# A two-layer graph kernel: wide sums, one-operation rows and a split row store in the first layer

## The chip, the core and the metric

The kernel runs on one core of a Trainium2 chip. The metric is the device time of one execution in microseconds, as the median of repeated runs. All rows come from one profiled execution.

## What is computed

`x` is 4096 x 256 and `adj` a sparse symmetric 0/1 matrix of 4096 x 4096 floats with ones on its diagonal. Two graph layers follow one another, each with a residual and a layer norm:

```python
deg = jnp.maximum((adj != 0).astype(jnp.float32).sum(-1), 1.0)
x = layernorm(x + relu((dinv * (adj + I) * dinv @ x + x) @ W + b))       # first layer, dinv = rsqrt(deg)
# second layer
attn_a = sigmoid(concat([adj @ x, x]) @ Wa.T + ba); attn_b = sigmoid(concat([adj @ x, x]) @ Wb.T + bb)
h = x @ W_sa; scores = s_left[:, None] + s_right[None, :]
e = where(adj != 0, exp(-leaky_relu(scores, 0.01)), 0); x_a = (e / (e.sum(1) + 1e-5)) @ h
x_b = adj @ (x @ W_gcnb) + b_gcnb
out = layernorm(x + sigmoid(attn_a * x_a + attn_b * x_b))
```

## The kernel before

**First layer.** `x @ W0` is formed first, as a high and a low part of 256 columns each, side by side in `X`. Then 32 row tiles of 128 rows are run. SP loads a tile's adjacency in four quarters of 512 KB into `raw` (`raw_quarter`, L352). ACT turns each quarter into bytes, `rowb`, and sums the degrees on the way (`to_bytes`, L674). PE turns the bytes as words (`turn`, L1265: eight transposes in two halves), ACT copies these to `adjw` (`copy_words`, L684), which stays in SBUF for the second layer. DVE unpacks a tile in four units into `af0` (`to_float`, L919, instruction L924). PE sums a tile in four units (`sum_unit`, L1275): for each of 32 blocks two matmuls of 256 columns, high part and low part, into the same 256 columns of one PSUM bank (L1284). In `tile` (L1294) PE turns tile m whole, then sums tile m-1.

For tile m-2, DVE then adds up and normalises the row: `combined` (L930: L936 scales the sum and adds the node's own part, L940 applies relu and the residual), `moments` (L943), `normed` (L961: L966 normalises, L970 makes a one-column shift, L972 writes the high part to `x1p`, L975 the low part) and four `dot`s (L951, instruction L955). POOL makes 1/sqrt(variance) between these (`norm_scale`, L555), the degrees (`degrees`, L538), the own part (`own_z`, L562: L571, L575, L578, 256 columns wide) and repairs one column (`fix`, L580). SP stores the row of tile m-5 (`tile_out`, L397) after all four quarters of tile m are issued (`stream`, L408). Two slots of packed adjacency are spilled to memory, 2 MB each in one DMA (`spill`, L403).

The unpacked unit of tile m may be written when PE has summed that unit of tile m-1; so every engine runs its own tile order, one to three tiles apart, held together by semaphores that count tiles.

**Second layer.** Eight blocks of 32 steps; a step is ten matmuls of 512 columns on PE (L1379, L1380, L1395, L1396, L1399), fed by ACT (L768, L772, L781), DVE (L1040) and POOL (L612). While step 0 of the first block starts, DVE still finishes the rows of the last two tiles (L1128 to L1146). The last block ends in a tail of its own for four row tiles (L1194 to L1251 on DVE, L649 to L669 on POOL, L851 to L883 on ACT, L1449 to L1478 on PE).

Of the kernel before, what the change touches and what calls it, by code (L numbers as in the profile page):

```python
# [11 lines left out]
P = 128  # L12
# [20 lines left out]
SHIFT = 1.0 / 15.0  # L33
FOLD = -1.0 / 240.0
TILE0 = 8
AGGR0 = 3
LEAD = 2
XT_SLOTS = 3
TILE1 = 7
# [3 lines left out]
def two_layer_graph_kernel(nc, x, adj, W0, b0, Wsa, asa, Wg, bg, Wa, ba, Wb, bb, out):  # L43
# [17 lines left out]
    with ExitStack() as ctx:  # L61
# [29 lines left out]
        consts = keep("consts", [P, 5], F32)  # L91
# [4 lines left out]
        rstd = keep("rstd", [P, 2], F32)  # L96
        lg = keep("lg", [P, 2, 2], F32)
# [22 lines left out]
        u = keep("u", [P, D], F32)  # L120
# [26 lines left out]
        ones4, _, at = sb("ones4", [P, P], F32, at=at)  # L147
        w4, _, at = sb("w4", [P, TPB, D], F32, at=a_X)
# [79 lines left out]
        s_dots = sem("s_dots")  # L228
        s_x1out = [sem(f"s_x1out{i}") for i in range(2)]
# [21 lines left out]
        s_shift = sem("s_shift")  # L251
        s_foldc = sem("s_foldc")
# [84 lines left out]
        LATE_STEP = 13  # L337
        LATE_TILES = (NG - 2) * PACK
        SL_STEP = 11
# [11 lines left out]
        def _(sp):  # L351
# [51 lines left out]
            def spill(k):  # L403
                sp.wait_ge(s_word, 2 * TPB * (k + 1))
                sp.dma_start(spill_dram[k], adjw[:, slot_of(k), :, :].rearrange("p a n -> p (a n)"))\
# [53 lines left out]
            sp.wait_ge(s_conv, 4 * NT)  # L459
            xs_in(0, 0)  # L460
            sp.wait_ge(s_turn, 2 * NT)
            sp.wait_ge(s_slout, 16)
            sp.dma_start(slB0[:, :], sl_rows(0, TPB)).then_inc(s_slB[0], 16)
            xs_in(1, 1)
            for m in range(NT + 1, NT + 3):
                stream(m, m % TPB)
            xs_in(2, 2)
            stream(NT + 3, 3)
            xs_in(3, 3)
            stream(NT + 4, 0)  # L470
            xs_in(4, 4)
# [42 lines left out]
            res_out(last - 1, TPB - 1)  # L514
            sp.wait_ge(s_step, NT * (NB - 1))
            for t in range(TPB):
                sp.dma_start(xe4[:, t, :], x1_dram[rows_of(last + t, t), :]).then_inc(s_xe4, 16)
            for t in range(TPB):
# [10 lines left out]
        def _(pool):  # L529
            pool.memset(ident[:, :], 0.0).then_inc(s_const, 1)  # L530
            pool.memset(ones[:, :], 1.0).then_inc(s_const, 1)
            for c, v in enumerate((-0.5, -1.0, EPS_NORM, 1.0, 0.0)):
                pool.memset(consts[:, c:c + 1], v).then_inc(s_const, 1)
            pool.wait_ge(s_const, 7)
# [44 lines left out]

            def fix(m, i):  # L580
# [40 lines left out]
            for k in range(NT):  # L621
                low(k, k)
                if k == 5:
                    norm_scale(1, s_c0, TILE0 * (NT - 1) + AGGR0, s_rstd0, NT - 1)
                if k == 9:
# [24 lines left out]
            pool.memset(ones4[:, :], 1.0).then_inc(s_one4, 1)  # L650
# [3 lines left out]
            for t in range(TPB):  # L654
                pool.wait_ge(s_xl4, 1 + t)
                pool.tensor_scalar(xe4[:, t, D:2 * D], xe4[:, t, D:2 * D], 0.5, None, ALU.add).then_inc(s_xl4, 1)
                pool.wait_ge(s_xl4, 2 + t)
                pool.tensor_tensor(xe4[:, t, 0:D], xe4[:, t, 0:D], xe4[:, t, D:2 * D], ALU.add).then_inc(s_x4, 1)
            for t in range(TPB):
                pool.wait_ge(s_mv4, t + 1)  # L660
                pool.tensor_tensor(vr4[:, t:t + 1], mv4[:, t, 1:2], consts[:, 2:3], ALU.add).then_inc(s_vr4, 1)
# [4 lines left out]
                if t < TPB - 1:  # L666
                    pool.wait_ge(s_nv4, t + 1)
                    pool.wait_ge(s_rs4, t + 1)
                    pool.tensor_tensor(nm4[:, t, 1:2], nm4[:, t, 0:1], rs4[:, t:t + 1], ALU.mult).then_inc(s_nm4, 1)  # L669

        @block.scalar
        def _(act):
# [22 lines left out]

            def z_high(q):
# [4 lines left out]
            def tile(m, t, prev):  # L701
# [16 lines left out]
            for q in range(NQ):  # L718
# [8 lines left out]
                if q in (11, 12):  # L727
                    copy_words(0, slot_of(0), 0, q - 11)
            for s in range(SPILL + 1):
                if s == SPILL:  # L730
                    act.wait_ge(s_prep, 9)
                for t in range(2 if s == 0 else 0, TPB):
                    tile(s * TPB + t, t, slot_of(s - 1 if t == 0 else s))
# [5 lines left out]
            def chunk_tiles(s):  # L739
                for t in range(TPB):  # L740
                    tile(s * TPB + t, t, slot_of(s - 1 if t == 0 else s))

            act.wait_ge(s_spill, 16 * SPILL)
            chunk_tiles(SPILL + 1)
            for t in range(TPB):
                tile((SPILL + 2) * TPB + t, t, slot_of(SPILL + (1 if t == 0 else 2)))
                if t == 1:
                    sl_copy(0, TPB, bank[6])
            with act.Fori(SPILL + 3, NB - 1) as s:
# [39 lines left out]
            for k in range(NT):  # L789
                step(k, slB0[:, :], 0, k, True)  # L790
                if k == SL_STEP + 4:
# [715 lines left out]
```

## Time and profile before

| what | value |
|---|---|
| median of 3 runs | 963.02 us (961.89 to 963.09) |
| the profiled execution | 956.34 us, of which the span from first to last instruction is 954.5 us |
| PE / DVE / ACT / POOL busy in the span | 99% / 72% / 70% / 60% |
| granted TensorE clock | 0.997 of full speed |

The shares are means over two layers with different limits, so the first layer has to be read from windows of its own. A matmul's duration is longer than its share of the engine's time, since matmuls are pipelined: how often one starts is what counts.

### The profile page before, as it was taken

The numbers are of one execution on the slowest core, as the hardware profiler recorded it, in microseconds if no ns is written. First come the engines' busy times: TensorE is split into PE (matmuls) and PEld (weight loads), VectorE is DVE, ScalarE is ACT, GpSimd is POOL, SyncE is SP. The second block draws the span as 40 slices with busy tenths as digits, with TensorE's granted clock in tenths as the row PEclk, the third lists the DMA queues.
The fourth block names the chain that finished last, engine by engine and source line by source line (L and its number), as shares of the span: only waits on it lengthen the run. The fifth ranks groups of instructions, "written<-read, shape, count | busy, mean of one in ns | idle before, by whom it ended". The sixth has DMA issues, their size and how long they took to land.

```text
span 954.5 us, 19791 instructions
## 1 busy us (share of the span) xinstructions
PE 944.2 (99%) x5554; PEld 838.7 (88%) x5554; DVE 691.5 (72%) x1387; ACT 667.6 (70%) x1233; POOL 571.0 (60%) x767
## 2 busy tenths in 40 slices
PE   9999999999999999999999999999999999999996
PEld 9999999999999788888888888888888888888885
DVE  5788888889888743577577667757757766875774
ACT  6876566666562787867867877777787786677773
POOL 0366667767775665565565555656565665665665
PEclk9999999999999999999999999999999999999998
DMA  9899998888884245434363433333343342434322
GB/s 319 242 314 375 365 330 285 288 288 300 295 285 141 67 160 186 189 139 154 117 231 112 140 123 115 143 108 142 113 146 118 108 161 99 154 104 148 121 93 72
DMA packets 54060, 176.42 MB, mean 185 GB/s; under 512 B 6370, under 2 KB 20482, under 8 KB 45186
## 3 DMA queue, kind: packets, MB, share of 16 engines
q1 hardware_dynamic: 54018, 175.94, 53.6%
q8 instruction: 16, 0.26, 0.1%
q14 instruction: 26, 0.21, 0.1%
HBM read 159.12 MB, written 16.79 MB: 184 GB/s over the span
## 4 chain that ended last, share of the span: by engine, by line
PE 97%; DVE 2%; ACT 0%; issue 0%; POOL 0%; POOLq 0%; DVEq 0%; ACTq 0%
PE bank L1284 25%; PE bank L1395 12%; PE bank L1399 12%; PE bank L1396 12%; PE bank L1380 12%; PE bank L1379 12%; PE bank L1413 4%; PE bank L1272 3%; PE bank L1326 2%; PE bank L1311 1%; PE bank L1258 0%; PE bank L1452 0%; DVE st L1224 0%; DVE w L1215 0%; PE bank L1429 0%
## 5 line engine op out<-in xcount | busy, mean ns | idle before, releaser
L612 POOL TENSOR_TENSOR elo<-em,ehi 128x512 fp32r<-128x512 f32 x256 | 338.6, 1323 | 249.4 <-ACT ehi L781 249.4
L1040 DVE SCALAR_TENSOR_TENSOR em<-bank,qsr,af 128x512 f32<-128x512 f32 x256 | 191.1, 749 | 180.6 <-ACT bank L772 175.8
L1284 PE MATMUL bank<-X,af 128*128 128x256 f32 x2048 | 253.1, 284 | 0.0
L1284 PEld LDWEIGHTS bank<-X,af 128*128 128x128 f32 x2048 | 247.4, 192 | 0.0
L768 ACT ACTIVATE af<-adjw 128x512 fp32r (+1 forms) x256 | 161.3, 630 | 100.3 <-PE bank L1380 89.6
L1395 PE MATMUL bank<-ehi,xs 128*128 128x512 f32 x512 | 199.5, 390 | 1.1 <-ACT ehi L781 1.1
L1379 PE MATMUL bank<-af,xs 128*128 128x512 f32 x512 | 199.8, 390 | 0.0
L1380 PE MATMUL bank<-af,xs 128*128 128x512 f32 x512 | 199.5, 390 | 0.0
L1396 PE MATMUL bank<-ehi,xs 128*128 128x512 f32 x512 | 199.4, 389 | 0.0
L772 ACT ACTIVATE bank<-slB,nsr 128x512 f32 (+1 forms) x256 | 173.1, 676 | 5.8 <-DVE em L1040 5.8
L781 ACT CAST ehi<-em 128x512 fp32r<-128x512 f32 x256 | 155.3, 607 | 6.7 <-DVE em L1040 6.7
L1399 PE MATMUL bank<-elo,xs 128*128 128x512 f32 x512 | 157.7, 389 | 0.0
L681 ACT ACTIVATE rowb<-raw 128x1024 uint8<-128x1024 f32 x128 | 134.7, 1055 | 21.4 <-DMA raw<-in_adj_dram 14.9
L1395 PEld LDWEIGHTS bank<-ehi,xs 128*128 128x128 f32 x512 | 96.1, 188 | 22.0 <-ACT ehi L781 1.6
L1399 PEld LDWEIGHTS bank<-elo,xs 128*128 128x128 f32 x512 | 96.0, 188 | 20.5 <-POOL elo L612 0.4
L1396 PEld LDWEIGHTS bank<-ehi,xs 128*128 128x128 f32 x512 | 96.1, 188 | 20.3
L1379 PEld LDWEIGHTS bank<-af,xs 128*128 128x128 f32 x512 | 96.1, 188 | 19.9 <-DVE otA_lo L1050 1.1
L1380 PEld LDWEIGHTS bank<-af,xs 128*128 128x128 f32 x512 | 96.1, 188 | 18.5
L924 DVE TENSOR_SCALAR af<-adjw 128x1024 fp32r (+1 forms) x128 | 89.4, 698 | 22.7 <-PE bank L1284 16.8
L687 ACT COPY adjw<-bank 128x512 f32<-128x512 f32 (+1 forms) x64 | 37.0, 580 | 74.5 <-PE bank L1272 74.5
L955 DVE SCALAR_TENSOR_TENSOR bank<-u,VB 128x256 f32<-128x256 f32 x128 | 54.5, 445 | 0.0
L560 POOL TENSOR_TENSOR rstd<-vare,consts 128x1 f32<-128x1 f32 x60 | 44.1, 735 | 4.7
(145 smaller groups left out, 1061.9 us busy)
## 6 DMA issues: line engine op xcount, KB each, us to landing
raw<-in_adj_dram SPq DMA_DIRECT2D x128, 512.0 KB, 5.5
xs<-x_parts SPq DMA_DIRECT2D x64, 1024.0 KB, 4.9
x_parts<-x1p SPq DMA_DIRECT2D x32, 256.0 KB, 5.6
xe<-x_parts SPq DMA_DIRECT2D x32, 256.0 KB, 3.9
xres<-in_x_dram SPq DMA_DIRECT2D x32, 128.0 KB, 5.4
adj_spill<-adjw SPq DMA_DIRECT2D x2, 2048.0 KB, 10.6
adjw<-adj_spill SPq DMA_DIRECT2D x2, 2048.0 KB, 9.3
X_in<-in_x_dram SPq DMA_DIRECT2D x7, 512.0 KB, 10.0
```

The lines of the kernel that those rows point to most:

```text
L612: pool.tensor_tensor(elo[:, k % EH_SLOTS, :], em[:, k % EM_SLOTS, :], ehi[:, k % EH_SLOTS, :].bitcast(F32), ALU.subtract).then_inc(s_elo, 1)
L681: act.activation(rowb[:, t % 2, q * QUARTER:(q + 1) * QUARTER], raw[:, q, :], ACT.Copy, bias=ZERO, accum_out=degq[:, t % 2, q:q + 1]).then ...
L768: act.activation(af[:, k % AF_SLOTS, :], chunk, ACT.Copy, bias=-ZERO).then_inc(s_af, 1)
L772: act.activation(e1x[0 if first else k % 2][:, :], sl, ACT.Exp, bias=nsr[:, T * PACK + b:T * PACK + b + 1], scale=SLOPE - 1.0).then_inc(s_ ...
L781: act.copy(ehi[:, (k - 1) % EH_SLOTS, :], em[:, (k - 1) % EM_SLOTS, :]).then_inc(s_ehi, 1)
L1040: dve.scalar_tensor_tensor(out=em[:, k % EM_SLOTS, :], in0=e1x[0 if first else k % 2][:, :], scalar=qsr[:, col:col + 1], in1=af[:, k % AF_ ...
L1284: ins = pe.matmul(bank[i][:, 0:D], af0[:, unit, j * P:(j + 1) * P], X[:, unit * JU + j, part * D:(part + 1) * D], start=(unit == 0 and j = ...
L1379: pe.matmul(accA[c][:, :], hi[c], a, start=(k == 0), stop=False, skip_group_check=True)
L1380: ins = pe.matmul(accA[c][:, :], lo[c], a, start=False, stop=(k == NT - 1), skip_group_check=True)
L1395: pe.matmul(accE[c][:, :], hi[c], eh, start=(k == 0), stop=False, skip_group_check=True)
L1396: pe.matmul(accE[c][:, :], lo[c], eh, start=False, stop=False, skip_group_check=True)
L1399: ins = pe.matmul(accE[c][:, :], hi[c], el, start=False, stop=(k == NT - 1), skip_group_check=True)
```

## The change

The diff changes the following; names are those of the code.

- PE: one matmul of 512 columns (high and low part together) in place of two of 256; the two halves of `turn` are issued ahead of units 0 and 2 instead of both ahead of unit 0.
- DVE: `combined` adds the bank's two halves in two operations; a row is one operation, `u * rstd + shift` (`row`); high part to ACT (`row_high`), low part one subtraction a tile later (`row_low`); the last two dots of a row come a tile later with it. `u` is doubled. Once ahead of the loop the dot vectors are corrected (`fold_vectors`, with four sums on ACT).
- POOL: `norm_shift` makes `rstd` and the shift (two operations more, one column each) and comes first in its tile, `fix` is one tile later, then `degrees` and `own_z`.
- ACT: `copy_words` of tile m lies between the byte conversions of tile m+1, with `row_high` ahead of the last quarter.
- SP: the store of a row and the load of `xres` are issued between the third and the fourth quarter; a spill is four DMAs of 512 KB, one a tile.
- The step from the first to the second layer: DVE's order, ACT's `row_high`, SP's order of `xs`; some late tables three steps later.
- The tail: the bias product as one 2-row fp32r matmul, gates for two tiles at a time, the residual of three tiles on POOL, other orders.

```diff
-TILE0 = 8
+TILE0 = 4
@@ SP
             def stream(m, t):
                 if there(m):
-                    raw_in(m, t)
+                    for q in range(3):
+                        raw_quarter(m, t, q)
                 if there(m - 5):
                     tile_out(m - 5, (t - 5) % TPB)
                 if there(m - 1):
                     tile_in(m - 1, (t - 1) % 4)
+                if there(m):
+                    raw_quarter(m, t, 3)
                 for k in range(SPILL):
-                    if isinstance(m, int) and m == TPB * (k + 1) + 2:
-                        spill(k)
+                    for piece in range(PIECES):
+                        if isinstance(m, int) and m == TPB * (k + 1) + 2 + piece:
+                            spill(k, piece)
@@ POOL
+            def norm_shift(m, i):
+                pool.wait_ge(s_c0, TILE0 * m + AGGR0)
+                pool.tensor_scalar(shift[:, i:i + 1], mv[:, i, 0:1], MEAN, u[:, i, ONES:ONES + 1], ALU.mult, ALU.add)\
+                    .then_inc(s_shift, 1)
+                norm_scale(i, s_c0, TILE0 * m + AGGR0, s_rstd0, m)
+                pool.wait_ge(s_shift, 2 * m + 1)
+                pool.wait_ge(s_rstd0, 2 * m + 2)
+                pool.tensor_scalar(shift[:, i:i + 1], shift[:, i:i + 1], rstd[:, i:i + 1], SHIFT, ALU.mult, ALU.mult)\
+                    .then_inc(s_shift, 1)
             def tile(m, t):
+                if there(m - 2):
+                    norm_shift(m - 2, t % 2)
+                if there(m - 3):
+                    fix(m - 3, (t - 3) % 2)
                 if there(m):
                     degrees(m, t)
-                if there(m - 2):
-                    norm_scale(t % 2, s_c0, TILE0 * (m - 2) + AGGR0, s_rstd0, m - 2)
-                if there(m):
                     own_z(m, t)
-                if there(m - 2):
-                    fix(m - 2, t % 2)
@@ ACT
+            def row_high(m, i):
+                act.wait_ge(s_c0, TILE0 * m + 4)
+                after(act, s_x1out[i], 8 * (m - i))
+                act.copy(x1p[:, i, 0:D], u[:, i, :]).then_inc(s_x1h, 1)
                 if there(m):
-                    to_bytes(m, t, 0)
-                    to_bytes(m, t, 1)
-                copy_words(m - 1, prev, (t - 1) % TPB, 0)
+                    copy_words(m, slot, t, 0)
+                if there(m + 1):
+                    to_bytes(m + 1, (t + 1) % TPB, 0)
+                    to_bytes(m + 1, (t + 1) % TPB, 1)
                 if there(m):
-                    to_bytes(m, t, 2)
-                    to_bytes(m, t, 3)
-                copy_words(m - 1, prev, (t - 1) % TPB, 1)
+                    copy_words(m, slot, t, 1)
+                if there(m + 1):
+                    to_bytes(m + 1, (t + 1) % TPB, 2)
+                if there(m - 2) and not (isinstance(m, int) and m == NT):
+                    row_high(m - 2, t % 2)
+                if there(m + 1):
+                    to_bytes(m + 1, (t + 1) % TPB, 3)
@@ DVE
+                dve.scalar_tensor_tensor(out=ui, in0=sums[:, D:2 * D], scalar=rdeg[:, t, 0:1], in1=own,
+                                         op0=ALU.mult, op1=ALU.add).then_inc(s_pl, 1)
+                dve.wait_ge(s_pl, 2 * m + 1)
+                dve.scalar_tensor_tensor(out=ui, in0=sums[:, 0:D], scalar=rdeg[:, t, 0:1], in1=ui,
+                                         op0=ALU.mult, op1=ALU.add).then_inc(s_pl, 1)
...
+            def row(m, t):
+                dve.wait_ge(s_shift, 2 * m + 2)
+                dve.tensor_scalar(u[:, i, :], u[:, i, :], rstd[:, i:i + 1], shift[:, i:i + 1], ALU.mult, ALU.add)\
+                    .then_inc(s_c0, 1)
+            def row_low(m, t):
+                dve.wait_ge(s_x1h, m + 1)
+                dve.tensor_tensor(x1p[:, i, D:2 * D], u[:, i, :], x1p[:, i, 0:D].bitcast(F32), ALU.subtract)\
+                    .then_inc(s_x1, 1)
             def tile(m, slot, t):
                 if there(m - 2):
-                    combined(m - 2, e)
+                    combined(m - 2, (t - 2) % TPB)
+                    moments(m - 2, (t - 2) % TPB)
                 to_float(m, slot, t, 0)
-                if there(m - 2):
-                    moments(m - 2, e)
+                if there(m - 3):
+                    row_end(m - 3, (t - 3) % TPB)        # row_low, dot 2, dot 3
                 to_float(m, slot, t, 1)
                 if there(m - 2):
-                    normed(m - 2, e)
+                    normed(m - 2, (t - 2) % TPB)         # row, dot 0, dot 1
                 to_float(m, slot, t, 2)
-                if there(m - 2):
-                    dot(m - 2, e, 2)
-                    dot(m - 2, e, 3)
                 to_float(m, slot, t, 3)
@@ PE
-                    for part in range(2):
-                        ins = pe.matmul(bank[i][:, 0:D], af0[:, unit, j * P:(j + 1) * P],
-                                        X[:, unit * JU + j, part * D:(part + 1) * D],
+                    ins = pe.matmul(bank[i][:, :], af0[:, unit, j * P:(j + 1) * P], X[:, unit * JU + j, :],
...
-                if there(m):
-                    for h in range(2):
-                        turn(m, i, h)
                 for unit in range(UNITS):
+                    if there(m) and unit % 2 == 0:
+                        turn(m, i, unit // 2)
                     sum_unit(m - 1, (i - 1) % 2, unit)
@@ the tail
-                pe.matmul(qA_last[t][:, 0:D], ones4[0:1, :], bgB[0:1, :], start=False, stop=True,
+                pe.matmul(qA_last[t][:, 0:D], onesr[0:2, :], bias[0:2, :], start=False, stop=True,
```

## Rows read from the trace of the kernel before

**Rows 1.** The page, busy time by engine over the span.
```profile
PE 944.2 (99%) x5554; PEld 838.7 (88%) x5554; DVE 691.5 (72%) x1387; ACT 667.6 (70%) x1233; POOL 571.0 (60%) x767
```
**Rows 2.** Windows: busy us (instructions) of each engine, PE clock, DMA share, GB/s.
```profile
80.00:120.00 40.00, 40.00 (x339) 40.00 (x338) 35.34 (x97) 26.64 (x49) 26.47 (x56) 1.00 0.98 361
80.00:280.00 200.00, 200.00 (x1688) 199.98 (x1687) 176.99 (x472) 126.12 (x237) 140.74 (x281) 1.00 0.91 310
```
**Rows 3.** Timeline of PE, one whole tile: start us, us, instruction, count.
```profile
47.30 1.04 PE L1272 MATMUL bank<-ident,rowb 128*128 128x128 f32 x8
48.09 7.92 PE L1284 MATMUL bank<-X,af 128*128 128x256 f32 x64
55.84 1.04 PE L1272 MATMUL bank<-ident,rowb 128*128 128x128 f32 x8
```
**Rows 4.** Timeline of PE, one step of the second layer, ten matmuls.
```profile
500.99 0.39 PE L1379 MATMUL bank<-af,xs 128*128 128x512 f32 x1
...
503.25 0.28 PE L1413 MATMUL bank<-Wsa_sb_hi,otE_hi 128*128 128x258 f32 x1
```
**Rows 5.** DVE's groups, 80 to 280 us: busy us, mean ns, idle before.
```profile
L924 DVE TENSOR_SCALAR af<-adjw 128x1024 fp32r (+1 forms) x94 | 65.0, 691 | 13.7 <-PE bank L1284 12.2 <-ACT adjw L687 0.6
L975 DVE SCALAR_TENSOR_TENSOR x1p<-u,row_sb,x1p 128x256 fp32r<-128x256 f32 x24 | 22.3, 928 | 0.0
L966 DVE TENSOR_SCALAR u<-u,mv,rstd 128x256 f32<-128x256 f32 x23 | 15.5, 675 | 1.7
L972 DVE TENSOR_SCALAR x1p<-u,row_sb 128x256 fp32r<-128x256 f32 x24 | 12.1, 503 | 1.1 <-DVE row_sb L970 0.2
L936 DVE SCALAR_TENSOR_TENSOR u<-bank,rdeg,pre 128x256 f32<-128x256 f32 x23 | 10.8, 472 | 0.0
L940 DVE SCALAR_TENSOR_TENSOR u<-u,xres 128x256 f32<-128x256 f32 x23 | 9.8, 425 | 1.8
L970 DVE TENSOR_SCALAR row_sb<-u 128x1 f32<-128x1 f32 x23 | 3.5, 154 | 1.2
```
**Rows 6.** POOL's groups, 80 to 280 us.
```profile
L560 POOL TENSOR_TENSOR rstd<-vare,consts 128x1 f32<-128x1 f32 x23 | 21.2, 921 | 1.8
L551 POOL TENSOR_SCALAR degs<-degs 128x1 f32<-128x1 f32 x23 | 8.4, 365 | 4.8 <-POOL degs L549 4.8
```
**Rows 7.** Waits, 80 to 280 us: who waited for whom, total us, times, longest.
```profile
POOL vare L558 <- DVE mv L949: 24.0, 23, 1.5
POOL xones L585 <- DVE x1p L975: 12.9, 24, 0.9
```
**Rows 8.** Timeline, POOL and DVE: a busy tile, then the quiet last one.
```profile
208.41 0.99 POOL L578 TENSOR_TENSOR pre<-pre,b0B 128x256 f32<-128x256 f32 x1
...
208.73 0.95 DVE L975 SCALAR_TENSOR_TENSOR x1p<-u,row_sb,x1p 128x256 fp32r<-128x256 f32 x1
...
308.80 0.41 DVE L966 TENSOR_SCALAR u<-u,mv,rstd 128x256 f32<-128x256 f32 x1 [0.94 <-POOL rstd L560]
...
310.12 0.48 DVE L975 SCALAR_TENSOR_TENSOR x1p<-u,row_sb,x1p 128x256 fp32r<-128x256 f32 x1
```
**Rows 9.** Timeline of PE, the second layer's steps 0 and 1.
```profile
311.47 0.40 PE L1379 MATMUL bank<-af,xs 128*128 128x512 f32 x1
...
313.69 0.50 PE L1395 MATMUL bank<-ehi,xs 128*128 128x512 f32 x1 [1.12 <-ACT ehi L781]
...
315.64 0.40 PE L1379 MATMUL bank<-af,xs 128*128 128x512 f32 x1
```
**Rows 10.** The chain that ended last, in its tail: start us, us, what.
```profile
938.54 0.62 PE bank L1459 x2
...
940.08 0.64 PE bank L1459 x2
...
941.28 0.64 DVE gc L1200
```
**Rows 11.** The page's DMA issues: count, KB each, median us to landing.
```profile
raw<-in_adj_dram SPq DMA_DIRECT2D x128, 512.0 KB, 5.5
```

More of the change, by code:

```diff
@@ L38 @@
 XT_SLOTS = 3
+PIECES = 4
 TILE1 = 7
@@ L463, in _ @@
             sp.dma_start(slB0[:, :], sl_rows(0, TPB)).then_inc(s_slB[0], 16)
+            sp.wait_ge(s_conv, 4 * NT)
+            xs_in(0, 0)
             xs_in(1, 1)
-            for m in range(NT + 1, NT + 3):
-                stream(m, m % TPB)
+            stream(NT + 1, 1)
             xs_in(2, 2)
+            stream(NT + 2, 2)
             stream(NT + 3, 3)
             xs_in(3, 3)
+            xs_in(4, 4)
             stream(NT + 4, 0)
-            xs_in(4, 4)
             xs_in(5, 5)
@@ L517, in _ @@
                 sp.dma_start(xe4[:, t, :], x1_dram[rows_of(last + t, t), :]).then_inc(s_xe4, 16)
+            res_out(last - 1, TPB - 1)
             for t in range(TPB):
@@ L622, in _ @@
                 low(k, k)
+                if k == 3:
+                    fix(NT - 2, 0)
                 if k == 5:
-                    norm_scale(1, s_c0, TILE0 * (NT - 1) + AGGR0, s_rstd0, NT - 1)
-                if k == 9:
+                    norm_shift(NT - 1, 1)
+                if k == 14:
                     fix(NT - 1, 1)
@@ L728, in _ @@
                     copy_words(0, slot_of(0), 0, q - 11)
+            act.wait_ge(s_prep, 9)
+            act.wait_ge(s_vb, 16 * 5)
+            for v in range(4):
+                after(act, s_vsum, v - 1)
+                act.activation(junk[:, v % 2, :], VB[:, v, :], ACT.Copy, accum_out=vfold[:, 0, v:v + 1])\
+                    .then_inc(s_vsum, 1)
             for s in range(SPILL + 1):
[L730 to L733, printed above, removed]
+                for t in range(1 if s == 0 else 0, TPB):
+                    tile(s * TPB + t, t, slot_of(s))
             def sl_copy(half, n, turned_sl):
@@ L790, in _ @@
                 step(k, slB0[:, :], 0, k, True)
+                if k == 1:
+                    row_high(NT - 2, 0)
+                if k == 10:
+                    row_high(NT - 1, 1)
                 if k == SL_STEP + 4:
@@ L953, in dot @@
                 if v >= 2:
-                    dve.wait_ge(s_c0, m * TILE0 + 4 + v)
+                    dve.wait_ge(s_dot, 3 * m + v - 1)
+                elif v == 0:
+                    after(dve, s_dot, 3 * m)
+                else:
+                    after(dve, s_dots, m)
                 dve.scalar_tensor_tensor(
-                    out=junk[:, v % 2, :], in0=u[:, :], scalar=1.0, in1=VB[:, v, :],
+                    out=junk[:, v % 2, :], in0=u[:, t % 2, :], scalar=1.0, in1=VB[:, v, :],
@@ new lines, in fold_vectors @@
+            def fold_vectors():
+                dve.wait_ge(s_vsum, 4)
+                dve.scalar_tensor_tensor(out=vfold[:, 1, :], in0=VB[:, :, ONES], scalar=MEAN, in1=vfold[:, 0, :],
+                                         op0=ALU.mult, op1=ALU.add).then_inc(s_vfold, 1)
+                dve.wait_ge(s_vfold, 1)
+                dve.tensor_scalar(vfold[:, 0, :], vfold[:, 1, :], FOLD, None, ALU.mult).then_inc(s_vfold, 1)
+                dve.wait_ge(s_vfold, 2)
+                for v in range(4):
+                    dve.tensor_scalar(VB[:, v, :], VB[:, v, :], vfold[:, 0, v:v + 1], None, ALU.add)\
+                        .then_inc(s_vfold, 1)
+                dve.wait_ge(s_vfold, 6)
+                dve.memset(VB[:, :, ONES], 0.0).then_inc(s_vfold, 1)
+                dve.wait_ge(s_vfold, 7)
@@ L1130, in _ @@
             moments(NT - 2, a)
-            normed(NT - 2, a)
-            dot(NT - 2, a, 2)
-            dot(NT - 2, a, 3)
+            row_end(NT - 3, b - 2)
             dve.wait_ge(s_tabe, len(EARLY))
             step(0, 0, True)
+            row(NT - 2, a)
+            dot(NT - 2, a, 0)
+            dot(NT - 2, a, 1)
+            combined(NT - 1, b)
             step(1, 1, True)
-            combined(NT - 1, b)
             for k in range(2, NT):
                 step(k, k, True)
+                if k == 2:
+                    row_end(NT - 2, a)
                 if k == 4:
@@ L1282, in sum_unit @@
                 for j in range(JU):
-                    for part in range(2):
-                        ins = pe.matmul(bank[i][:, 0:D], af0[:, unit, j * P:(j + 1) * P],
-                                        X[:, unit * JU + j, part * D:(part + 1) * D],
-                                        start=(unit == 0 and j == 0 and part == 0),
-                                        stop=(unit == UNITS - 1 and j == JU - 1 and part == 1))
+                    ins = pe.matmul(bank[i][:, :], af0[:, unit, j * P:(j + 1) * P], X[:, unit * JU + j, :],
+                                    start=(unit == 0 and j == 0), stop=(unit == UNITS - 1 and j == JU - 1))
                 ins.then_inc(s_mm, 1)
```

167 lines of the change are left out of this document (93 added, 74 removed).

## The prediction, written before the changed kernel ran

> **What bounds the kernel now.** I read the page first: PE is busy 99% of the span [rows 1]. That alone says little, since matmuls overlap, so I went to a window that holds only the first layer's steady run. From 80 to 280 us PE and its weight loads have no gap at all, DVE is busy 177.0 of 200 us, POOL 140.7, ACT 126.1, DMA 0.91 [rows 2]. The idle times say the same from the other side: DVE waits for PE every tile, POOL for DVE, and no wait of PE stands among them [rows 5, 7]. So a tile's time there is PE's: from one tile's transposes to the next 55.84 - 47.30 = 8.54 us [rows 3]. In the second layer PE is the bound too, at one matmul of 512 columns every (503.25 - 500.99) / 10 = 0.226 us [rows 4]; the steady steps are not changed. The third place is the tail, where the chain runs through single operations [rows 10].
>
> **The sums.** The 64 matmuls of a tile start every (7.92 - 0.28) / 63 = 0.121 us, 0.28 us being the drain of the last one: call it 0.120, since with 64 x 0.120 = 7.68 us there is 0.86 us left of the 8.54 for the eight transposes, 0.108 each, and they start 0.79 us ahead of the first sum [rows 3]. A matmul of 512 columns with weights of its own, in the same type, costs 0.226 us [rows 4]. A tile after the change is 32 x 0.226 = 7.23 plus the same 0.86, that is 8.09 to 8.12 us (0.226 or 0.227); I take 8.12, a gain of 0.42 us. Over 32 tiles that is 13.4 us, if PE stays the bound. The transposes cost the same in two groups of four: each still takes its slot. The wait of the second half lies in mid tile now; ahead of it ACT has had half a tile more.
>
> The Trainium skill, "TensorE: Matmul & The Clock Gate", section "Back-to-back issue gap", prices a matmul at N/2.4 plus 2.5 ns. By that 64 narrow ones would take 7.0 us and 32 wide ones 6.9, a gain of 0.08 us a tile and 2.6 us in all. The rows do not agree: 0.120 and 0.226 us lie 13 ns above the streaming time of their columns, and it is this fixed part that is saved 32 times a tile.
>
> **DVE.** It must stay below 8.12 us a tile. Now it is busy 177.0 / 200 x 8.54 = 7.56 us, with 0.52 us of waiting for PE (12.2 us over 23.4 tiles) [rows 2, 5]. Out go L975, L966, L972 and L970: 0.928 + 0.675 + 0.503 + 0.154 = 2.26 us. In come a second half-sum, 0.472 as L936; a row, 0.41 as the undisturbed L966 or 0.675 as the usual one; a low part, 0.425 as L940 or 0.928 as L975 [rows 5, 8]. That is 1.31 to 2.08, so 6.61 to 7.38 us busy, and with the 0.47 us of its other gaps 7.1 to 7.85. It stays under PE at both ends. A new wait is that of the row for POOL's shift; behind it stand two dots and the last two unpackings, for which PE waits only some two units later.
>
> **POOL** is the narrow place. It is busy 6.01 us a tile and waits (24.0 + 12.9) / 23 = 1.6 us for DVE [rows 2, 7], so its own loop takes 8.54 - 1.6 = 6.94 us. `norm_shift` adds two one-column operations. The nearest row is L551, 0.365 mean, after a gap of 0.2 (4.8 / 23) [rows 6]: 2 x 0.57 = 1.13, which makes 8.07 us. Below, with operations of 0.154 us as the one-column L970 on DVE and no gap, 7.25; above, with each held up by an unpacking of 0.69 in front of it, 9.4 [rows 5]. I take 8.07: just under 8.12. Now `norm_shift` waits for DVE's moments with `fix`, `degrees` and `own_z` queued behind; a loop that just fits hides that wait.
>
> What makes this uncertain is seen in one row pair: L975 starts at 208.73, while POOL's L578 runs to 209.40, and takes 0.95 us; with POOL idle the same operation takes 0.48, and L966 0.41 instead of 0.675 [rows 8, 5]. The two engines hold each other up. The Trainium skill, "SBUF — State Buffer", section "SBUF: two separate sides", has this as an exclusive lock of a shared port pair, taken by a two-port or two-input DVE operation against POOL for a whole instruction; the rows agree. It speaks against the change, which puts a chain of four POOL operations behind the moments, exactly where DVE issues an unpacking, a two-input subtraction and two dots.
>
> **ACT** gains `row_high`, a copy of 256 columns that has no row of its own. Its bounds are nothing and the 0.99 us of POOL's L578 [rows 8]; I take 0.5, as L972 of that width on DVE [rows 5]. Now 126.1 / 200 x 8.54 = 5.4 us a tile, then 5.9, at most 6.4, of 8.12 [rows 2]. It now waits for DVE's row ahead of the fourth quarter's conversion; the transposes that need that quarter come half a tile later.
>
> **DMA and SP.** A tile moves four quarters of 512 KB [rows 11], a store of 256 KB and a load of 128 KB: 2.49 MB, at 8.12 us 307 GB/s. The stretch at 0.98 share moved 361 [rows 2], so it fits. In the eight tiles with a spill quarter it is 3.01 MB, 371 GB/s: up to 8.35 - 8.12 = 0.23 us a tile, 1.9 us, if the lead of the loads is used up; I take nothing, since loads run some tiles ahead. The store of a row now stands ahead of the fourth quarter on SP; it waits for POOL's `fix`, but the fourth quarter must wait for its conversion anyway. A quarter lands after 5.5 us and its slot comes round every 8.12, which leaves 1.5 us for conversion and issue: enough, without much to spare.
>
> **Before the loop** ACT gets four sums over 256 columns and DVE eight operations on the dot vectors, at most as wide. Eight of 0.43 us (L940) are 3.4 us [rows 5]. They lie under PE's sum of tile 0, as long as that of rows 3, by whose end one unpacked unit of tile 1 must be there: nothing; 3.4 us if that cover is gone.
>
> **Between the layers** PE's step 0 starts at 311.47 and step 1 at 315.64, 4.17 us for ten matmuls that need 2.26: 1.9 us lost, as the first `em` waits behind DVE's last rows [rows 9]. Now step 0 comes ahead of the row on DVE, so its part goes; step 1 still waits for the last tile's sum, then three operations (0.47, 0.47, 0.43), `em`, and ACT and POOL behind it. What is late next is step 1, by some 0.9. Gain 1.0 us (0 to 1.9).
>
> **The tail.** Two bias products (0.62 and 0.64) ahead of the second tile's logits shrink to a slot of 0.12 each: 1.0 us. The second gate operation of 0.64 goes, since two tiles share one. Three residuals, of 0.425 each like L940, leave DVE's chain for POOL [rows 5, 10]. Together 1.6 to 2.9; POOL's additions of 256 columns, up to 0.99 us [rows 8], are slower than DVE's, so I take 2.0.
>
> **The sum:** 13.4 + 1.0 + 2.0 = 16.4 us. The profiled execution of 956.34 us would become 939.9, its span 938.1. The median of the timed runs is 963.02, 6.7 us above the profiled one; I take the same gain from it: 946.6 us.
>
> **Rivals.**
> (a) *POOL and DVE set the pace.* Holding each other up, POOL's loop comes to 8.2 to 8.5 us. For: 8.07 against 8.12 is no margin. Against: both engines have waiting of 0.5 and 1.6 us a tile, which goes first [rows 5, 7]. At 8.35 the sums give 0.19 x 32 = 6.1, in all 9.1: 954 us (949 to 959).
> (b) *Slower.* Place: POOL between DVE's moments and the row. If both new operations and the existing two each wait out an unpacking or a dot, 2 x 0.69 + 2 x 0.43 = 2.2 us [rows 5], and up to half of it is in L560's 0.921 already [rows 6], POOL's loop is 8.07 + 1.1 = 9.2 or more, and DVE waits for it every tile. From 8.54 + 3.0 / 32 = 8.63 us a tile on the kernel is slower; at 9.0 it is 0.46 x 32 - 3.0 = 12 us slower: 975 (965 to 985).
> (c) *The wide sum buys nothing:* columns alone count, 2 x 0.120 = 0.240 us for a wide matmul. Against: it is 0.226 in the second layer [rows 4], where every matmul has weights of its own too. Then 3.0 us are left: 960 us. The Trainium skill's rule ("TensorE: Matmul & The Clock Gate", "Back-to-back issue gap") comes out beside this rival: by it 2.6 + 3.0 = 5.6 us, 957.4.
>
> **How the numbers follow.** Forecast 0.72, (a) 0.15, (b) 0.07, (c) 0.06. The forecast's own range is 943.5 to 950: between-layer gain up to 1.9 and tail up to 2.9 below, spill and prologue losses above. With (a) and most of (c) the range is 943 to 958. A measurement here tells 0.2%, 1.9 us, from no change. Faster 0.89: all but (b) and slow ends; same 0.04; slower 0.07.
>
> **What would show it.** The distance of a tile's first transposes: 8.1 us says forecast, 8.2 to 8.5 (a), over 8.6 (b). Idle time of PE in front of the sums, with DVE's unpacking as its releaser, and DVE's row waiting for POOL's shift, say (a) or (b); none says PE still bounds. A wide matmul at 0.226 us against 0.240 tells (c). Step 1 of the second layer starting within 3.3 us of step 0 shows the gain between the layers, and a second bias product that starts a microsecond sooner after the first tile's weights that of the tail. The prediction is wrong in its main term if PE is not gapless from 80 to 280 us.

## The result and the profile after

| | before | after |
|---|---|---|
| median of four runs on one chip | 963.06 us (961.89 to 963.71) | 951.70 us (951.62 to 951.91) |
| the profiled execution (its span) | 956.34 us (954.5) | 951.65 us (949.9) |

The ratio on record is 0.9885, with a 95% interval of 0.987 to 0.990: by the medians the changed kernel is 11.4 us (1.2%) faster, against 16.4 us forecast. The two profiled executions lie only 4.7 us apart. Where each comes from is told below.

The page and the windows of the changed kernel, to be read beside [rows 1] and [rows 2]; the two short windows run from one tile's moments (the mean and variance of its rows, taken on DVE) to the next one's:

```profile
span 949.9 us, 17879 instructions
...
PE 936.3 (99%) x4526; PEld 781.2 (82%) x4526; DVE 687.5 (72%) x1355; ACT 680.3 (72%) x1271; POOL 601.3 (63%) x839
```

```profile
core 0: us, PE busy (x) PEld busy (x) DVE busy (x) ACT busy (x) POOL busy (x), PEclk, DMA share, GB/s
80.00:280.00 200.00, 199.54 (x968) 163.28 (x967) 172.59 (x447) 136.16 (x263) 164.41 (x329) 1.00 0.92 315
...
108.20:116.45 8.25, 8.25 (x42) 6.80 (x41) 7.31 (x19) 5.88 (x12) 6.87 (x15) 1.00 0.97 364
...
201.37:210.00 8.63, 8.63 (x44) 7.10 (x43) 7.41 (x19) 5.74 (x12) 7.00 (x15) 1.00 0.88 279
```

POOL went from 140.7 to 164.4 us, DVE from 177.0 to 172.6. Up to tile 10 the moments follow each other every 8.24 us, PE's pace; from tile 11, where DVE and POOL enter their loops, every 8.53 to 8.63, with 0.1 us more of busy time on either engine and longer gaps. PE's timeline shows the two paces:

```profile
204.01 0.60 PE L1367 MATMUL bank<-ident,rowb 128*128 128x128 f32 x4
204.36 3.92 PE L1378 MATMUL bank<-X,af 128*128 128x512 f32 x16
208.12 0.60 PE L1367 MATMUL bank<-ident,rowb 128*128 128x128 f32 x4
...
275.37 0.66 PE L1367 MATMUL bank<-ident,rowb 128*128 128x128 f32 x4
...
284.00 0.66 PE L1367 MATMUL bank<-ident,rowb 128*128 128x128 f32 x4 [0.20 <-ACT rowb L734]
```

At 204 us PE does half a tile in 4.11 us, 8.244 a tile; at 275 a tile takes 8.63. In between DVE falls behind PE: from the start of a tile's transposes to the moments taken meanwhile the distance (the lag) is 3.24 us at tile 9, 5.62 at tile 18, 7.5 at tile 27. Then the lead of the buffers is used up and PE goes at DVE's pace. The waits name where DVE stands, to be read beside [rows 7]:

```profile
ACT x1p L753 <- DVE u L1042: 34.7, 23, 2.0
ACT rowb L734 <- POOL rdeg L570: 21.3, 24, 1.1
DVE u L1042 <- POOL row_sb L607: 12.4, 23, 0.5
```

POOL's waits for DVE, 24.0 and 12.9 us before, are down to one of 0.2; DVE's row waits for POOL in every tile, 0.54 us. The two form a ring: DVE's moments feed POOL, POOL's shift (`row_sb` in the profile) feeds DVE's row, and the row stands ahead of the next moments. One tile of it, DVE's rows first (start us, us; L1022 takes the moments, L994 unpacks, L1042 is the row), then POOL's addition of the bias (L595) and its four operations between moments and row:

```profile
201.37 0.18 DVE L1022 BATCH_NORM_AGGREGATE mv<-stats 128x2 f32<-128x6 f32 x1 [0.15 <-DVE stats L1019]
201.74 0.87 DVE L994 TENSOR_SCALAR af<-adjw 128x1024 fp32r x1 [0.18 <-issue]
...
204.81 0.42 DVE L1042 TENSOR_SCALAR u<-u,rstd,row_sb 128x256 f32<-128x256 f32 x1 [0.54 <-POOL row_sb L607]
...
210.00 0.18 DVE L1022 BATCH_NORM_AGGREGATE mv<-stats 128x2 f32<-128x6 f32 x1 [0.15 <-DVE stats L1019]
```

```profile
201.32 0.74 POOL L595 TENSOR_TENSOR pre<-pre,b0B 128x256 f32<-128x256 f32 x1
202.17 0.82 POOL L601 TENSOR_SCALAR row_sb<-mv,u 128x1 f32<-128x1 f32 x1
203.07 0.25 POOL L575 TENSOR_TENSOR vare<-mv,consts 128x1 f32<-128x1 f32 x1
203.40 0.91 POOL L577 TENSOR_TENSOR rstd<-vare,consts 128x1 f32<-128x1 f32 x1
204.51 0.27 POOL L607 TENSOR_SCALAR row_sb<-row_sb,rstd 128x1 f32<-128x1 f32 x1 [0.20 <-POOL rstd L577]
```

From moments to row it is 3.44 us, from the row to the next moments 5.19. POOL itself waits for nobody: it takes up the moments 0.62 us after their end, 0.11 us behind its own addition. Over twelve tiles its loop is 8.56 us, 7.00 busy and 1.56 in gaps between its own operations.

Behind the first layer, PE of the changed kernel and two rows of the kernel before (the first matmul of step 5, and the first of the tail):

```profile
304.91 0.39 PE L1470 MATMUL bank<-af,xs 128*128 128x512 f32 x1
...
307.77 0.50 PE L1486 MATMUL bank<-ehi,xs 128*128 128x512 f32 x1 [1.79 <-ACT ehi L849]
...
309.18 0.50 PE L1486 MATMUL bank<-ehi,xs 128*128 128x512 f32 x1 [0.68 <-DVE u L1009]
...
321.22 0.39 PE L1470 MATMUL bank<-af,xs 128*128 128x512 f32 x1
...
934.34 0.36 PE L1543 MATMUL bank<-Wg_sb_hi,otA_hi 128*128 128x258 f32 x1 [0.33 <-DVE otA_lo L1145]
```

```profile
324.73 0.39 PE L1379 MATMUL bank<-af,xs 128*128 128x512 f32 x1
...
937.58 0.36 PE L1452 MATMUL bank<-Wg_sb_hi,otA_hi 128*128 128x258 f32 x1 [0.33 <-DVE otA_lo L1050]
```

With [rows 9] the 4.6 us between the two spans divide so:

| stretch | before | after | gain |
|---|---|---|---|
| start to step 0 | 311.47 | 304.91 | 6.56 |
| step 0 to step 5 | 13.26 | 16.31 | -3.05 |
| step 5 to the tail's first matmul | 612.85 | 613.12 | -0.27 |
| from there to the end | 16.92 | 15.56 | 1.36 |

### The profile page after: what moved, and what is told of

Same layout as the page of the kernel before. It is cut to its first block, busy times and chain, and to the rows that moved or that the text cites. A ratio compares the mean times of both kernels' runs of the same rounds, so it can differ in the third digit from the quotient of the medians.

```text
span 949.9 us, 17879 instructions
## 1 busy us (share of the span) xinstructions
PE 936.3 (99%) x4526; PEld 781.2 (82%) x4526; DVE 687.5 (72%) x1355; ACT 680.3 (72%) x1271; POOL 601.3 (63%) x839
## 4 chain that ended last, share of the span: by engine, by line
PE 64%; POOL 1%; issue 1%; DVE 0%; ACT 0%; POOLq 0%; ACTq 0%
PE bank L1490 12%; PE bank L1471 12%; PE bank L1470 12%; PE bank L1487 12%; PE bank L1486 12%; PE bank L1504 4%; PE bank L1543 1%; POOL elo L641 0%; PE bank L1520 0%; DVE otA_lo L1145 0%; PE bank L1550 0%; POOL rs L710 0%; POOL r L702 0%; ACT otA_hi L886 0%; POOLq L63 0%
## 5 line engine op out<-in xcount | busy, mean ns | idle before, releaser
L1378 PE MATMUL bank<-X,af 128*128 128x512 f32 x1024 | 251.2, 397 | 0.4 <-DVE af L994 0.4
L1378 PEld LDWEIGHTS bank<-X,af 128*128 128x128 f32 x1024 | 187.5, 188 | 39.2 <-DVE af L994 1.2
L994 DVE TENSOR_SCALAR af<-adjw 128x1024 fp32r (+1 forms) x128 | 94.3, 751 | 5.0 <-issue 3.1
L753 ACT CAST x1p<-u 128x256 fp32r<-128x256 f32 x32 | 13.0, 406 | 46.8 <-DVE u L1042 46.8
```

The costliest lines, as they stand in the source:

```text
L1378: ins = pe.matmul(bank[i][:, :], af0[:, unit, j * P:(j + 1) * P], X[:, unit * JU + j, :], start=(unit == 0 and j == 0), stop=(unit == UNIT ...
```

## The experiments

The theory was first: POOL's loop of 8.53 us sets the pace. Rivals: DVE's own work does; PE's pace is all there is. Diffs are shortened to what they do. The runs were taken on several chips; the kernel before beside them had medians of 961.89 to 962.54 us. The table has every run; "pace" is the mean distance of the moments that lie between 150 and 250 us, "to row" the mean from moments to row there, "0 to 5" PE's time from step 0 to step 5.

| kernel | median us | PE's tile | pace | to row | step 0 | 0 to 5 |
|---|---|---|---|---|---|---|
| changed | 951.70 | 8.24, later 8.5 | 8.56 | 3.44 | 304.91 | 16.31 |
| pool_minus2 | 945.85 | 8.24 | 8.24 | 2.63 | 301.94 | 13.32 |
| dve_minus | 944.58 | 8.24 | 8.25 | 3.31 | 301.84 | 12.47 |
| narrow | 955.49 | 8.55 | 8.54 | 3.40 | 311.90 | 12.98 |
| pool_unrolled | 947.10 | 8.24 | 8.34 | 3.39 | 301.88 | 14.67 |
| shift_on_dve | 946.24 | 8.24 | 8.24 | 2.85 | 302.02 | 13.64 |
| scale_on_act | 1006.92 | 10.4 | 10.45 | | | |
| scale_on_act_early | 951.80 | 8.24, later 8.4 | 8.38 | 3.25 | 304.36 | 16.80 |
| turn_together | 943.42 | 8.15 | 8.19 | 2.84 | 299.46 | 13.56 |
| spread | 945.35 | 8.24 | | | 301.94 | 12.82 |
| together_spread | 942.26 | 8.15 | | | 299.23 | 12.80 |

### The kernel before once more

> The kernel before, unchanged, for a second profile. Its first profiled execution took 956.3 us, its timed runs 961.9 to 963.7. If that one profile was an execution of its own kind, the new one takes about 963 us and the place of the 6.7 us can be read by setting the two traces side by side; if it is 956 again, profiling this kernel takes time out of it, and the changed kernel (951.65 profiled, 951.7 timed) does not have whatever is taken out.

The profiled execution took 961.8 us. In this comparison 10 of 29 executions of the kernel before took 956 to 957 us and 19 took 961.7 to 964.1: there are two ways in which it runs. Its waits from 40 to 325 us (the first profile has 1.2 us in 2 waits there), then a window and PE's timeline between the layers:

```profile
DVE u L966 <- POOL rstd L560: 19.8, 31, 0.9
```

```profile
315.00:320.00 5.00, 1.84 (x5) 1.41 (x6) 3.75 (x12) 3.12 (x6) 1.94 (x4) 0.82 0.01 2
```

```profile
318.16 0.75 PE L1395 MATMUL bank<-ehi,xs 128*128 128x512 f32 x1 [3.94 <-ACT ehi L781]
318.71 0.63 PE L1396 MATMUL bank<-ehi,xs 128*128 128x512 f32 x1
319.14 0.63 PE L1395 MATMUL bank<-ehi,xs 128*128 128x512 f32 x1
```

In the longer way DVE waits for POOL in every tile, POOL for the moments (19.5 us in 23 waits from 80 to 280 us), and the moments follow every 8.70 us from tile 9 on, against PE's 8.55; DVE's lag grows from 4.6 to 7.75 us. Step 0 comes 1.65 us later (313.12), PE then waits 3.94 us, and behind that the granted clock is 0.82: these matmuls start 0.43 us apart, as at the lower level of 1.2 GHz, in place of 0.23. The span is 5.5 us longer than the first profile's, 1.65 up to step 0 and 3.9 in the five steps behind it. So most of the 6.7 us comes of a ring of DVE and POOL that the kernel before closes, by their times, in 19 of 29 executions. The four timed runs in the result are all of this longer way; against the shorter one the change gains some 5 us.

### Two operations less on POOL, or shorter dots on DVE

The first leaves the shift out, so that the mean stays in the row; the second takes each dot over 32 of its 256 columns.

```diff
-  tensor_scalar(shift, mv[0], MEAN, u[ONES]); norm_scale(...); tensor_scalar(shift, shift, rstd, SHIFT)
+  norm_scale(...)                                                                  # pool_minus2
-  scalar_tensor_tensor(out=junk, in0=u, scalar=1.0, in1=VB[v], ...)
+  scalar_tensor_tensor(out=junk[0:32], in0=u[0:32], scalar=1.0, in1=VB[v][0:32], ...)   # dve_minus
```

> The changed kernel without the two one-column operations that norm_shift adds on POOL; the row is scaled and a constant added, so the mean is not taken out of it. Theory (POOL's loop of 8.53 us a tile sets the pace, PE could do 8.24): POOL loses between 0.56 and 1.4 us a tile and comes below 8.24; PE has no wait in the sums through tile 31, its tile is 8.24 throughout, the lag of 3 to 4 us behind PE at the end of the layer is gone, and the time is 946.5 to 949.5 us. Rival (DVE's instructions set the pace): DVE does the same work as before, the tile stays at 8.5 from tile 26 on and the time at 951 to 952. Rival (the 8.24 of PE is all there is to it, the lag costs nothing): 949.5 to 951.7.

> The changed kernel with the four dots of a row over 32 of its 256 columns: DVE loses about 4 x 0.22 = 0.9 us a tile, the gates and the attention terms come out of a part of the row. Theory (POOL): POOL's operations are the same and so is its loop, 8.5 us a tile; the time is 950.5 to 952. Rival (DVE): with 0.9 us less the loop comes below 8.24, the sums are without a wait, and the time is 946.5 to 949.5. If POOL is only slow because DVE's dots hold it up, its operations get shorter in this run and the time is between.

The first did what the theory said, 945.85 us. The second did not: POOL has the same operations and yet the tile takes 8.25 us, the kernel 944.58. One of its tiles, to be read beside the one from 201.37 us above, and its waits:

```profile
198.77:207.04 8.27, 8.27 (x42) 6.82 (x41) 6.30 (x20) 5.89 (x12) 6.64 (x15) 1.00 0.88 293
```

```profile
DVE u L1042 <- POOL row_sb L607: 21.7, 24, 0.9
...
DVE af L994 <- PE bank L1378: 11.5, 25, 0.9
```

DVE still waits for the row, longer than before, and still keeps up. POOL's 15 operations take 6.64 us in this tile, 7.00 in the other (6.69 and 7.00 in the mean of twelve, with 1.56 of gaps in both): with DVE's dots shorter, POOL is held up less, the third case of the expectation, though the time went all the way to PE's pace. So POOL's loop has no length of its own; DVE's operations are part of it. Both runs shorten that loop and the ring (moments, POOL's four operations, row, two dots, two unpackings, three additions, moments) at once: the limit is the pair, and shortening it on either side opens it. Which of the two holds first is told below, by the multiplication on ACT.

### Narrow sums again

```diff
-  matmul(bank[:, 0:512], af0_j, X[j, 0:512])
+  for half in range(2): matmul(bank[:, 0:256], af0_j, X[j, half * 256:(half + 1) * 256])
```

> The changed kernel with 64 matmuls of 256 columns into one half of the bank, as before, and one half-sum; all else changed. The forecast (PE alone bounds) would have the tile go from 8.24 to 8.55 us and the time to 951.7 + 32 x 0.3 = 961 us. The theory that POOL's loop of 8.53 already sets the pace has less to lose: PE and POOL then run at the same 8.55, the lag at the end of the layer is not built up, and the time is 956 to 958.5.

955.49 us (one of ten executions took 965, which stays unexplained), below the range of the theory. PE alone:

```profile
201.66 0.60 PE L1364 MATMUL bank<-ident,rowb 128*128 128x128 f32 x4
202.01 4.08 PE L1376 MATMUL bank<-X,af 128*128 128x256 f32 x32
205.93 0.60 PE L1364 MATMUL bank<-ident,rowb 128*128 128x128 f32 x4
```

Half a tile is 4.27 us, against 4.12 with wide sums: the wide sum gains 0.30 us a tile, 9.7 us over 32, of which 7.0 arrive at step 0 and 3.8 are left at the end. With narrow sums (and one half-sum less on DVE) the pair at 8.54 us is no limit, and the first five steps take 12.98 us. The theory put too much on it by half a microsecond; the forecast's 961 is out.

### The ring opened without leaving work out

```diff
-  with pool.Fori(SPILL + 1, NB) as s: for t in range(4): tile(4 * s + t, t)
+  for m in range(12, 32): tile(m, m % 4)                                           # pool_unrolled
   # shift_on_dve: both operations on DVE, the first behind an unpacking, the second behind row_end
-  dve.tensor_scalar(u, u, rstd, shift, mult, add)
+  dve.tensor_scalar(u, u, shift, rstd, add, mult)
```

> The changed kernel with POOL's tiles 12 to 31 written out one by one in place of a loop over groups of four; every instruction is there, only the addresses and the values waited for are constants. In the profile of the changed kernel the moments follow each other every 8.24 us up to tile 10, while POOL's tiles are written out, and every 8.55 from tile 11, where the loops begin; POOL is busy for 6.87 and 7.00 us a tile in the two, but its additions of the own row start 0.38 instead of 0.14 us after the degrees. Theory (the loop's bookkeeping on POOL is what puts the pair of DVE and POOL above PE's 8.24): the tile stays at 8.24 through tile 31, PE waits for nothing in the sums, the time is 945.5 to 948. Rival (the two engines hold each other up whatever the bookkeeping; tiles 4 to 10 only lived on a start with much slack): no change, 951 to 952.

> The changed kernel with norm_shift's two one-column operations moved from POOL to DVE (one after the first unpacking, one after the row before's dots), and the row written as (u + shift) x rstd. The whole computation is there. Theory (the pair is held up by POOL's chain): POOL loses at least 0.56 us a tile, DVE gains 2 x 0.154 and some waiting, 0.4 us of the 1.0 it has; the loop is below 8.24 and the time 945.5 to 948.5. Rival (DVE is the narrow one; the run with shorter dots gained 7.1 us, the one with two fewer operations on POOL 5.9): DVE's tile becomes 8.8 to 9 us and the time 955 to 962.

947.10 and 946.24 us, both inside the range of the theory. Written out, POOL's tile brings the pace from 8.56 to 8.34: the loop's bookkeeping is 0.2 of the 0.3 us, and the pair stays 0.1 us over PE's pace, with a lag that grows from 3.0 to 4.7 us and does not use up the buffers' lead by the last tile. With the shift on DVE the row comes 2.85 us behind the moments in the mean, 0.6 sooner, and waits for POOL no more:

```profile
207.08 0.18 DVE L1014 BATCH_NORM_AGGREGATE mv<-stats 128x2 f32<-128x6 f32 x1 [0.16 <-DVE stats L1011]
...
210.01 0.42 DVE L1035 TENSOR_SCALAR u<-u,row_sb,rstd 128x256 f32<-128x256 f32 x1
```

POOL waits for DVE (17.2 us in 19 waits) and DVE for PE (13.5 in 22) again, as in [rows 7]; DVE's two operations take 0.20 and 0.14 us. The rival, DVE too narrow, is out: DVE has two operations more than in the changed kernel and keeps PE's pace.

### The multiplication on ACT

```diff
-  pool: z = hi + lo;  z = z * (rdeg + 1);  pre = z + b0
+  pool, tile m: z = hi + lo      act: z = z * (rdeg + 1)      pool, end of tile m + 1: pre = z + b0
```

> The changed kernel with the multiplication of the own row by the degree (0.48 us on POOL and a gap of 0.28) moved to ACT, and the addition of the bias put off to POOL's next tile. The whole computation is there. Theory: POOL loses 0.5 to 0.76 us a tile and the loop comes below 8.24; ACT gains 0.4 us and has 2.5 to spare; 945.5 to 948.5. Rival: POOL now waits for ACT, which stands behind PE's turned words, and the tile is 8.5 or more: 951 to 956.

1006.92 us, a miss by 60. POOL's L596 adds the bias, DVE's L1017 uses it; POOL's rows, then DVE's:

```profile
210.01 0.73 POOL L596 TENSOR_TENSOR pre<-pre,b0B 128x256 f32<-128x256 f32 x1
213.40 1.02 POOL L602 TENSOR_SCALAR row_sb<-mv,u 128x1 f32<-128x1 f32 x1 [2.66 <-DVE mv L1033]
```

```profile
210.84 0.48 DVE L1017 SCALAR_TENSOR_TENSOR u<-bank,rdeg,pre 128x256 f32<-128x256 f32 x1 [2.41 <-PE bank L1389]
...
213.00 0.18 DVE L1033 BATCH_NORM_AGGREGATE mv<-stats 128x2 f32<-128x6 f32 x1 [0.16 <-DVE stats L1030]
```

DVE starts 0.1 us behind POOL's addition and POOL 0.2 behind DVE's moments: with the addition at the end of its tile, all of POOL's tile has come into the ring, which now takes 10.45 us. (The line blames PE for DVE's wait; POOL's addition came last.) Moved ahead of the degrees:

> The run before with the multiplication on ACT took 1007 us. There the bias was added at the end of POOL's next tile, so that DVE's sum had to wait for the whole of that tile, and POOL's next tile for DVE's moments: a ring of POOL's 7.8 us and DVE's 2.6. Here the bias is added ahead of the degrees, everything else as there. Theory of the ring: it is open again, DVE's sum finds its input 4 us early, and the time is 945.5 to 949 us, as ACT's copy takes 0.4 us of the 2.5 that it has to spare. Rival (ACT's multiplication itself, behind PE's turned words and ahead of the conversions, is what cost 55 us): the time stays above 990.

951.80 us: the theory of the wider ring holds (55 us are back), the rest of the expectation fails. POOL is busy 158.3 us from 80 to 280 in place of 164.4 and now waits for the moments (15.6 us in 24 waits), but the ring itself is hardly shorter:

```profile
202.31 0.18 DVE L1033 BATCH_NORM_AGGREGATE mv<-stats 128x2 f32<-128x6 f32 x1 [0.15 <-DVE stats L1030]
...
205.58 0.41 DVE L1053 TENSOR_SCALAR u<-u,rstd,row_sb 128x256 f32<-128x256 f32 x1 [0.55 <-POOL row_sb L608]
...
210.65 0.18 DVE L1033 BATCH_NORM_AGGREGATE mv<-stats 128x2 f32<-128x6 f32 x1 [0.15 <-DVE stats L1030]
```

3.27 + 5.07 = 8.34 us. Here each engine waits for the other (DVE for the row 12.5 us in 23 waits), so this is the ring alone, at 8.38 us in the mean. That answers the first theory: in the changed kernel POOL's loop holds first, and costs 0.2 us a tile (8.56 against 8.38); behind it stands the ring, 0.14 us over PE's 8.24. The division is rough: in dve_minus and narrow too POOL hardly waits for the moments (0.2 and 2.6 us from 80 to 280), and yet its loop has PE's pace, so a hold-up can stand in for a wait. In time it is worth nothing: step 0 comes 0.55 us sooner, the five steps behind it take 0.49 longer.

### The kernel before, written out

The edit is that of pool_unrolled, in the kernel before.

> The kernel before with POOL's tiles written out in place of its loop. The kernel before takes 956 to 957 us in some executions and 962 to 964 in others; in a profile of the longer kind the moments follow each other every 8.55 us up to tile 9 and every 8.70 from there on, so that DVE falls 3 us behind PE, in the shorter kind every 8.55 throughout. Theory (POOL's bookkeeping in the loop decides, as in the changed kernel): all executions take 955.5 to 957.5. Rival (the order in which DVE and POOL got into step at the start decides): both kinds are there as before, median 961 to 963.

Both ways are still there (956.5 to 962.1, median 960.8); the longer one has a pace of 8.64 us in place of 8.70. The bookkeeping adds to the ring of the kernel before but is not what closes it. What decides at the start which way an execution takes stays open.

### The last two microseconds

On the kernel with the shift on DVE:

```diff
-  if unit % 2 == 0: turn(m, i, unit // 2)
+  if unit == 0: turn(m, i, 0); turn(m, i, 1)                    # turn_together
-  k == 2: row_end    k == 4: moments    k == 7: row, dots    k == 12: row_end
+  one operation a step: k == 3 row_low, 4 dot, 5 dot, 6 moments, ... 14 dot, 15 dot   # spread
```

> The kernel with the shift on DVE (946.2 us, PE without a wait in the sums, 8.244 us a tile) with both halves of a tile's transposes ahead of its first sums, as the kernel before had them. The forecast had 8.12 us a tile: 32 x 0.2267 + 8 x 0.1085. In the trace the first nine or so matmuls behind each group of four transposes start every 0.230 to 0.236 us and the later ones every 0.2267, which makes 0.06 us for each group. Theory (the excess comes with each change from transposes to sums): one change less a tile, 8.18 us, 944 to 944.6. Rival (it comes with the place in the tile, where DVE and ACT read and write): 8.24 and 946 to 946.5, or more, as ACT must have all four quarters converted earlier.

> The kernel with the shift on DVE (946.2 us), with DVE's work on the last two rows moved within the first steps of the second layer: one operation a step from step 3 to 15 instead of three at step 2, three at step 7 and three at step 12. In the former PE loses 2.3 us in steps 0 to 4 against 4 x 2.265: step 2's product waits behind a low part of 1.49 us and a dot of 1.51, each held up by POOL's low part of 1.29 us, and step 4's behind the moments. Theory (it is this queue on DVE that PE waits for): 1.3 to 2.0 us come back, 944.2 to 945. Rival (the pipeline of ACT, DVE, ACT and POOL has to fill in any case): 945.8 to 946.5.

> The shift on DVE, both halves of the transposes together, and DVE's work on the last two rows spread over steps 3 to 15: the three edits that gained 5.5, 2.8 and 0.9 us. The whole computation is there. If they are independent (the sums, the change between transposes and sums, DVE's queue in the first steps), the time is 943.4 - 0.9 = 942.5 us. If the shorter sums leave DVE further behind at the end of the layer, so that the first steps are filled by its work in any order, it stays at 943.4 or above.

943.42, 945.35 and 942.26 us; the last is what the sum of the two said, the fastest kernel of the study and 2.1% below the 962.04 of the kernel before beside it. PE with the halves together:

```profile
112.70 1.03 PE L1382 MATMUL bank<-ident,rowb 128*128 128x128 f32 x8
113.49 7.52 PE L1393 MATMUL bank<-X,af 128*128 128x512 f32 x32
120.84 1.03 PE L1382 MATMUL bank<-ident,rowb 128*128 128x128 f32 x8
```

8.15 us a tile, 0.09 less. With two groups some nine matmuls behind each group start mostly 0.229 to 0.236 us apart; here it is two, then 0.2267. Spread gained 0.9 us, less than the 1.3 expected, and the expectation had the wrong step: step 4 is now on time (2.27 us behind step 3 in place of 3.09), but step 2 is as late as it was (3.57 us behind step 1). Its delay comes from step 1's product, which stands behind the last tile's additions, and not from the rows. What had held step 4, in the kernel with the shift on DVE (L1059 is the low part, L1024 a dot, L633 POOL's low part in the second layer):

```profile
306.11 1.29 POOL L633 TENSOR_TENSOR elo<-em,ehi 128x512 fp32r<-128x512 f32 x1 [2.29 <-ACT ehi L841]
306.19 1.49 DVE L1059 TENSOR_TENSOR x1p<-u,x1p 128x256 fp32r<-128x256 f32 x1
...
307.76 1.40 POOL L633 TENSOR_TENSOR elo<-em,ehi 128x512 fp32r<-128x512 f32 x1 [0.36 <-ACT ehi L841]
...
307.95 1.51 DVE L1024 SCALAR_TENSOR_TENSOR bank<-u,VB 128x256 f32<-128x256 f32 x1
```

## Why the prediction was right, and where it was not

The sign and the range (943 to 958) hold, the forecast's mechanism does not. That PE stays the bound (0.72) is true to tile 25; what came is rival (a), DVE and POOL at 8.2 to 8.5 us, for which 954 (949 to 959) was worked out. By its own test, "wrong in its main term if PE is not gapless from 80 to 280 us", it was wrong: 199.54 of 200, with 0.46 us just begun to be lost.

- **The sums**, 13.4 forecast, 6.56 measured. The missing 6.8 us are 2.9 for the pair of POOL and DVE (step 0 at 304.91 against 302.02 with the shift on DVE), 2.6 for the split transposes (302.02 against 299.46), and 1.4 left, of which 8.15 us in place of 8.12 makes 1.0. The failed step about PE is "The transposes cost the same in two groups of four". Of the wide sum, 0.42 us a tile was forecast; with the groups as they stand it is 0.30, with the halves together 0.40 (8.55 to 8.15). The formula of the Trainium skill ("TensorE: Matmul & The Clock Gate", "Back-to-back issue gap"), which the page gives for an isolated matmul, comes to 0.08 us as an estimate, and no run here agrees with it. Rival (c) is out: a wide matmul is at 0.2267 us once the transposes are past.
- **POOL.** 8.07 us was set against 8.12, and "a loop that just fits hides that wait". This is the step that failed: the loop came to 8.56 us without a wait for another engine in it. The two operations took 0.82 + 0.27 and 0.3 of gaps, 1.4 us in place of 1.13; the other 0.2 us is not traced to single operations. The prediction also summed each engine's own loop, and so missed the ring over both, which at 8.38 us would have passed 8.12 too.
- **DVE** at 7.3 to 7.4 us a tile lies in the forecast 6.6 to 7.4; "it stays under PE at both ends" left out 0.54 us for the row: with its gaps DVE's tile is 8.02 us, above the 7.85 forecast, and 8.56 with that wait. **ACT**'s `row_high` was put at 0.5 and is 0.407. **DMA**: nothing was forecast, and no wait for it stands among the changed kernel's from 80 to 280 us. (8.12 less 5.5 us leaves 2.6 us for a quarter's conversion and issue, not 1.5; nothing rested on it.)
- **Between the layers**, +1.0 forecast, -3.05 measured. 2.7 of it is DVE's lag, paid here (16.31 against 13.64 us with the shift on DVE). Without it, it is still -0.4: the 1.9 us that were lost at step 1 became 0.2 there, 1.3 at step 2, and 0.8 at step 4, behind the rows that the change put there and that POOL holds up. The question "what is late next" was stopped at step 1.
- **The tail**, 2.0 forecast (1.6 to 2.9), 1.36 measured, below the range. The two bias products gave 0.6 in place of 1.0: the second tile's logits come 2.54 us behind the tail's first matmul, 3.16 before. These are the logits, after and before:

```profile
936.88 0.16 DVE L1293 TENSOR_TENSOR lg<-bank,gatex 128x2 f32<-128x2 f32 x1 [1.06 <-PE bank L1550]
```

```profile
940.74 0.16 DVE L1196 TENSOR_TENSOR lg<-bank,gatex 128x2 f32<-128x2 f32 x1 [1.39 <-PE bank L1459]
```

- **The base.** "I take the same gain from it", from the median of the timed runs, took their 6.7 us for an offset. They were the longer way of the kernel before, in which DVE and POOL wait for each other. Against the profiled execution the forecast was 939.9 and the kernel took 951.65. That the point, 946.6, is only 5.1 us off is luck: this error went the other way.

## What to carry to other kernels

Where two engines hand work to and fro inside a tile, sum each engine's loop with its gaps, and the ring over both, with every operation at its held-up duration. Busy time doesn't show the limit: POOL was busy 82% of the window and DVE 86%. When the timed runs lie well above a profile, profile again before adding the difference as an offset. After a gain in one stage, follow the lag into the next: it is paid there.

## What the runs showed of the hardware

The second group of transposes in a tile cost 0.09 us among wide matmuls and nothing among narrow ones (8.54 us a tile with one group, [rows 3], and 8.55 with two). Why stays open. POOL's 512-column subtraction of 1.29 us stretched DVE's low part from 0.41 to 1.49 and a dot from 0.42 to 1.51 us; the Trainium skill ("SBUF — State Buffer", "SBUF: two separate sides") has this lock for DVE operations with two SBUF inputs, and the rows agree: both end 0.3 us behind POOL's operation. DVE's dots at 32 columns in place of 256 made POOL's same 15 operations 0.31 us a tile shorter (6.69 against 7.00). Writing POOL's 20 looped tiles out was worth 4.6 us of 951.7.
